# A pre-norm decoder layer on eight cores: first block by tiles, loads and calls reordered, a normalisation on another engine

### What does this kernel compute?

```python
x = x + attn(layernorm(x))       # 16 heads of 32, rotary embedding on Q and K, softmax, @ W_o.T
x = x + ctx_attn(layernorm(x))   # gelu(h @ ctx.T) @ ctx, ctx of 77 rows
x = x + ffn(layernorm(x))        # w = sign(weights); clip((h @ w.T) * scale + bias, -100, 100)

def layernorm(x, eps=1e-5):
    return (x - mean(x)) / sqrt(var(x) + eps)
```

### What does the change do?

- Block 0: each of the four tiles gets its own variance, inverse root and normalisation, and is turned as soon as it is normalised, into four PSUM banks (before: one inverse root for all four, and turning by column chunks into two banks).
- Loads: the weights of K go ahead of block 1, the first tables ahead of blocks 2 and 3; the keys of chunk 0 are loaded in four blocks, each after its own store, and the late weights ahead of the keys of chunk 1.
- The calls of VectorE and ScalarE in the first stage are put in another order.
- Half 0's two normalisations of two tiles each go from GpSimd to ScalarE, later by three steps of the loop. The early part of half 1's output product is split over steps 110 and 116 (before: both chunks at step 110).

```diff
-ROOT_LAG = 1
-EARLY_OUT = TAIL_AT["ctx", 0][-1] + 1
+NORM_LAG = 5
+EARLY_OUT = (110,116)
+FIRST_PRODUCTS = 0
...
-    def load_keys(self, sp, c):
+    def load_keys(self, sp, c, n=None):
+        at = slice(0, S) if n is None else slice(n * BLK, (n + 1) * BLK)
...
-                src = self.k_scr[half, row:row + HC * EH, :].rearrange("(h r) s -> r h s", r=EH)
-                sp.dma_start(self.ks[c % 3][r0:r0 + EH, :, :], src).then_inc(self.ks_in[c % 3], 16)
+                src = self.k_scr[half, row:row + HC * EH, at].rearrange("(h r) s -> r h s", r=EH)
+                sp.dma_start(self.ks[c % 3][r0:r0 + EH, :, at], src).then_inc(self.ks_in[c % 3], 16)
...
-        AHEAD = {1: (4, 4, 5, 7), 2: (8, 9, 12, 12), 3: (14, 15, 16, 16)}
+        AHEAD = {1: (4, 6, 6, 7), 2: (8, 9, 10, 11), 3: (15, 15, 16, 16)}
...
+        def turn_bank(n, c):
+            return V_BANKS[c] if n == 0 else T_BANKS[c % 2]
...
+                def load_key_block(n):
+                    sp.wait_ge(stored[0], STORES * (JOBS.index((1, n, 0)) // 2 + 1))
+                    stacks.load_keys(sp, 0, n)
...
                 first_block()
-                sp.dma_start(ident[:, :], ident_in).then_inc(id_in, 16)
+                first_weights()
                 load_x(1)
-                first_weights()
                 load_weights(0)
+                load_tables(0)
                 load_x(2)
                 load_x(3)
-                load_tables(0)
                 load_weights(2)
                 load_tables(1)
                 load_tables(2)
+                load_key_block(0)
                 load_tables(3)
                 load_queries()
-                load_keys(0)
+                load_key_block(1)
+                load_key_block(2)
+                load_key_block(3)
+                load_late()
                 load_keys(1)
-                load_late()
...
+                def variance_first(t):
+                    dve.wait_ge(aggr, t + 1)
+                    dve.tensor_scalar(var[:, 0, t:t + 1], mv[:, 0, t, 1:2], EPS, None, ALU.add).then_inc(var0_ok, 1)
...
                 def normalise_first(t):
-                    dve.wait_ge(rstd_ok, 1)
+                    dve.wait_ge(rstd0_ok, t + 1)
...
+                def turn_first():
+                    for t in range(TB):
+                        pe.wait_ge(normed, t + 1)
+                        for c in range(CH):
+                            ins = pe.transpose(ps[:, turn_bank(0, c), t * P:(t + 1) * P], xin[:, 0, t, c * P:(c + 1) * P], ident[:, :])
...
+    def normalise_first_half(self, act, k, t):
+        n = self.number(0, k, t)
+        act.wait_ge(self.aggr, n + 1)
+        act.activation(self.shift[:, 0, t:t + 1], self.mv[:, t, 0:1], ACT.Copy, scale=-1.0).then_inc(self.negated, 1)
+        act.wait_ge(self.negated, n + 1)
+        act.wait_ge(self.rstd_ok, n + 1)
+        act.activation(self.shift[:, 1, t:t + 1], self.shift[:, 0, t:t + 1], ACT.Copy, scale=self.rstd[:, t:t + 1]).then_inc(self.shift_ok, 1)
...
+        act.activation(self.xh[:, t, :], self.xr[:, t, :], ACT.Identity, bias=self.shift[:, 1, t:t + 1], scale=self.rstd[:, t:t + 1])\
+            .then_inc(self.normed, 1)
...
-                    if s == EARLY_OUT:
+                    if s in EARLY_OUT:
+                        c = EARLY_OUT.index(s)
                         for use in last_wo:
-                            tl.attention_out(pe, use, range(CH - 2))
+                            tl.attention_out(pe, use, range(c, c + 1))
...
-                            if s == TAIL_AT[stage, 0][t] + TAIL_LAG + ROOT_LAG:
+                            if s == TAIL_AT[stage, 0][t] + TAIL_LAG + 1:
                                 tl.inverse_root(pool, 0, n, t)
-                                tl.normalise(pool, 0, n, t)
```

More of the change, by code:

```diff
@@ L359, in project @@
         tab_in = [sem(f"tab_in{i}", st) for i in range(2)]
+        fill = pair[:, 0, 0, 0, :]
+        fill_ok = sem("fill_ok", st)
+        var0_ok, rstd0_ok = sem("var0_ok", st), sem("rstd0_ok", st)
         stats, aggr, var_ok, power_ok, rstd_ok, shift_ok = (sem(n, st) for n in ("stats", "aggr", "var_ok", "power_ok", "rstd_ok", "shift_ok"))
@@ L413, in first_block @@
                         sp.dma_start(xin[:, 0, t, :], x_t[0][:, t, :]).then_inc(x0_in[t], 16)
+                        if t == 0:
+                            sp.dma_start(ident[:, :], ident_in).then_inc(id_in, 16)
                 def first_weights():
@@ L475, in shifts @@
                     p = n % 2
-                    dve.wait_ge(rstd_ok, n + 1)
+                    dve.wait_ge(rstd_ok, n)
                     dve.scalar_tensor_tensor(shift[:, p, :], mv[:, p, :, 0], -1.0, rstd[:, p, :], ALU.mult, ALU.mult).then_inc(shift_ok, 1)
@@ L505, in low_pair @@
                     dve.tensor_tensor(pair[:, p, 1, :, :], prod[:, p, EC:OC + 1, :], pair[:, p, 0, :, :], ALU.subtract).then_inc(plo, 1)
+                dve.memset(fill, 1.0).then_inc(fill_ok, 1)
                 stat_of(0, 0)
+                aggregate(0, 0)
                 stat_of(0, 1)
+                variance_first(0)
                 stat_of(0, 2)
-                aggregate(0, 0)
                 aggregate(0, 1)
+                aggregate(0, 2)
+                variance_first(1)
+                variance_first(2)
@@ L512, in _ @@
+                normalise_first(0)
                 stat_of(0, 3)
-                aggregate(0, 2)
                 aggregate(0, 3)
-                variance(0)
-                normalise_first(0)
                 normalise_first(1)
+                variance_first(3)
                 normalise_first(2)
                 normalise_first(3)
-                stat_of(1, 0)
                 low_weights(1, 0)
                 low(0, 0)
+                low_weights(1, 1)
+                low(0, 1)
+                stat_of(1, 0)
@@ L523, in _ @@
                 stat_of(1, 1)
-                low(0, 1)
-                low_weights(1, 1)
                 low_weights(1, 2)
                 aggregate(1, 0)
+                low(0, 2)
+                stat_of(1, 2)
+                aggregate(1, 1)
+                aggregate(1, 2)
                 low_weights(1, 3)
-                stat_of(1, 2)
-                low(0, 2)
+                stat_of(1, 3)
+                aggregate(1, 3)
                 low_weights(0, 0)
-                stat_of(1, 3)
@@ L533, in _ @@
-                aggregate(1, 1)
+                variance(1)
                 low(0, 3)
-                aggregate(1, 2)
-                aggregate(1, 3)
+                shifts(1)
                 low_weights(0, 1)
-                variance(1)
+                low_weights(0, 2)
+                times_cos(0)
                 stat_of(2, 0)
+                times_sin(0, 0)
                 aggregate(2, 0)
-                low_weights(0, 2)
-                shifts(1)
                 stat_of(2, 1)
+                low_weights(0, 3)
@@ L544, in _ @@
+                times_sin(0, 1)
+                aggregate(2, 1)
                 stat_of(2, 2)
[L545 to L555, removed]
                 times_cos(1)
                 low(1, 0)
-                stat_of(3, 1)
@@ L559, in _ @@
-                aggregate(3, 1)
[L560 to L565, removed]
-                aggregate(3, 2)
[L567 to L571, removed]
+                aggregate(2, 2)
+                stat_of(2, 3)
+                aggregate(2, 3)
+                variance(2)
@@ new lines, in _ @@
+                times_sin(1, 0)
+                stat_of(3, 0)
+                shifts(2)
+                times_sin(1, 1)
+                low_pair(0)
+                low(1, 1)
+                aggregate(3, 0)
+                stat_of(3, 1)
+                stat_of(3, 2)
+                times_cos(2)
+                times_sin(2, 0)
+                low(1, 2)
+                low_pair(1)
+                aggregate(3, 1)
+                times_sin(2, 1)
+                low(1, 3)
+                stat_of(3, 3)
@@ L572, in _ @@
+                aggregate(3, 2)
                 aggregate(3, 3)
-                low_pair(1)
+                low(2, 0)
+                times_cos(3)
                 variance(3)
-                low(1, 3)
-                times_cos(3)
+                low_weights(2, 0)
+                shifts(3)
                 times_sin(3, 0)
-                shifts(3)
+                low_pair(2)
                 times_sin(3, 1)
-                low_pair(2)
-                low(2, 0)
                 times_cos(4)
+                low(2, 1)
@@ L583, in _ @@
                 times_sin(4, 0)
+                low(2, 2)
                 low_pair(3)
-                low(2, 1)
                 times_sin(4, 1)
+                low(2, 3)
                 times_cos(5)
@@ L589, in _ @@
                 times_sin(5, 1)
-                low(2, 2)
-                low(2, 3)
+                low_weights(2, 1)
                 low_pair(4)
-                low_weights(2, 0)
                 times_cos(6)
```

(111 more changed lines are left out.)

9 lines of the change are left out of this document (4 added, 5 removed).

### What did one profiled run look like?

How to read it: one execution, slowest core, us unless ns; L and a number is a source line. 1 busy time by engine, 2 the same in 40 slices (tenths; PEclk the granted TensorE clock), 3 DMA queues, 4 the chain that set the end, 5 groups by cost and what they waited for, 6 DMA issues and landing times.

```text
span 398.1 us, 7239 instructions; the slowest of 8 cores (390.5 to 398.1 us)
## 1 busy us (share of the span) xinstructions
PE 354.7 (89%) x2873; PEld 177.9 (45%) x2873; DVE 294.3 (74%) x356; ACT 207.7 (52%) x369; POOL 261.1 (66%) x127
## 2 busy tenths in 40 slices
PE   0796998999799989999999999999989996889883
PEld 0342454444243445554545555555544562444342
DVE  3877989971399557778879899798886853379866
ACT  1353673233014167667756767667654684667040
POOL 7013543429006449988999999999998795899210
PEclk9998999999899999999999999999999996999999
DMA  8994266978992059400570000000000000000101
GB/s 209 251 255 150 82 171 107 195 174 118 132 249 83 0 70 135 150 2 2 78 84 2 0 2 3 2 2 2 0 2 2 1 3 2 2 0 2 53 2 53
DMA packets 17513, 28.14 MB, mean 71 GB/s; under 512 B 1899, under 2 KB 10619, under 8 KB 16968
## 3 DMA queue, kind: packets, MB, share of 16 engines
q1 hardware_dynamic: 11720, 22.44, 28.6%
q10 hardware_dynamic: 5760, 5.25, 4.7%
HBM read 21.35 MB, written 6.29 MB: 69 GB/s over the span
## 4 chain that ended last, share of the span: by engine, by line
PE 37%; DVE 10%; POOL 6%; issue 5%; DMA 3%; ACT 2%; SPq 1%; ACTq 0%; POOLq 0%; DVEq 0%
PE ps L1256 11%; PE ps L1234 10%; PE ps L298 9%; POOL psum_p L1487 4%; PE ps L1243 3%; DVE rmax L314 3%; DMA ks<-k_scr 3%; PE ps L982 2%; DVE y L1148 1%; DVE rc L1407 1%; DVE psum_d L1396 1%; PE ps L991 1%; SPq L272 1%; ACT od L1331 1%; DVE aT L1413 1%
## 5 line engine op out<-in xcount | busy, mean ns | idle before, releaser
L314 DVE TENSOR_REDUCE rmax<-ps 128x2 f32<-128x1024 f32 x128 | 150.1, 1215 | 41.9 <-PE ps L298 41.7
L1487 POOL TENSOR_TENSOR psum_p<-psum_p,pr 128x1024 f32<-128x1024 f32 x69 | 164.7, 2386 | 18.0 <-ACT pr L1353 10.1
L1353 ACT ACTIVATE pr<-ps 128x512 f32<-128x512 f32 x256 | 139.8, 600 | 70.4 <-PE ps L1234 67.8
L1234 PE MATMUL ps<-qs,ks 97*128 97x256 f16 x512 | 87.0, 275 | 3.1 <-ACT pr L1353 1.8
L298 PE MATMUL ps<-ks,qs 96*128 96x512 f16 x256 | 77.3, 383 | 5.8 <-DMA ks<-k_scr 3.5
L1256 PE MATMUL ps<-pr,v_all 128*32 128x256 f32 x1024 | 72.7, 387 | 2.4 <-ACT od L1331 2.4
L1234 PEld LDWEIGHTS ps<-qs,ks 97*128 97x128 f16 x512 | 44.6, 97 | 57.0 <-issue 15.4
L845 POOL TENSOR_TENSOR prod<-prod 128x1024 f32<-128x1024 f32 x10 | 24.7, 2470 | 39.1 <-DVE prod L499 39.1
L669 PE MATMUL ps<-wvT,xT 128*128 128x512 f16 x192 | 46.6, 385 | 0.0
L653 PE MATMUL ps<-xT,wkT 128*128 128x512 f16 x192 | 44.5, 389 | 1.1 <-DVE xT L481 1.1
L1256 PEld LDWEIGHTS ps<-pr,v_all 128*32 128x32 f32 x1024 | 26.8, 109 | 28.0 <-ACT pr L1353 10.1
(11 more groups left out here) (100 smaller groups left out, 338.1 us busy)
## 6 DMA issues: line engine op xcount, KB each, us to landing
ks<-k_scr SPq DMA_DIRECT2D x24, 256.0 KB, 10.9
k_scr<-pair ACTq DMA_DIRECT2D x32, 128.0 KB, 3.0
xin<-in_x SPq DMA_DIRECT2D x3, 1024.0 KB, 9.7
qs<-q_scr SPq DMA_DIRECT2D x12, 128.0 KB, 11.6
xin<-in_x SPq DMA_DIRECT2D x4, 256.0 KB, 4.1
v_all<-in_wk SPq DMA_DIRECT2D x4, 256.0 KB, 9.3
v_all<-in_wq SPq DMA_DIRECT2D x1, 1024.0 KB, 14.1
tab<-in_cos SPq DMA_DIRECT2D x4, 256.0 KB, 8.5
```

What stands on the lines that cost most here:

```text
L314: dve.tensor_reduce(self.rmax[:, use.u % 2, use.h:use.h + 2, use.qt, use.kb], self.ring.slot(use), AX_X, ALU.max).then_inc(self.ring.freed, 1)
L1234: ins = pe.matmul(ps[:, sc_bank(s, half), i * QH:(i + 1) * QH], ks[c % 3][:, h, k * P:(k + 1) * P], qs[:, f, c * HC + h, :], start=True, s ...
L1353: act.activation(pr[:, s % NP, half, :], ps[:, sc_bank(s, half), :], ACT.Exp, scale=SM_SCALE).then_inc(ex, 1)
L1487: pool.tensor_tensor(acc, first, pr[:, s % NP, :, :].rearrange("p a n -> p (a n)"), ALU.add).then_inc(ps_p, 1)
```

### How fast was the old version?

| | |
|---|---|
| median of 3 runs | 398.39 us |
| profiled execution, its own time | 400.2 us |
| its span on the slowest core | 398.1 us |
| TensorE busy | 354.7 us (89%) |
| VectorE busy | 294.3 us (74%) |
| GpSimd busy | 261.1 us (66%) |
| ScalarE busy | 207.7 us (52%) |
| mean granted TensorE clock, cores | 0.974 to 0.992 |

### What was expected?

TensorE carries most of the time and waits in three places; ending waits at the start, keys and units 6 and 7 gives 5 + 2.5 + 5 = 12.5 us, so 386 us, range 379.5 to 393 us.

### Faster or slower?

New time over old: 1.031, so slower.

| | before | after |
|---|---|---|
| median | 398.31 us (397.95 to 398.63, 4 executions) | 410.99 us (410.63 to 411.39, 4 executions) |
| ratio, 95% interval | | 1.031 (1.029 to 1.034) |
| profiled execution, own time | 400.2 us | 410.63 us |
| its span on the slowest core | 398.1 us | 408.5 us |
| TensorE busy | 354.7 us (89%) | 376.6 us (92%) |

The change makes the kernel 3.1% slower. Every execution of this first timing (the four of the median and two more, of 409.61 and 410.73 us) had cores with a low clock on at least one die, and the ratio is taken from the executions in which both dies had them.

A forecast was written before the change was run, and what follows sets the result against it.

The forecast's parts named there:

- The strongest way to the other side: ScalarE waits for GpSimd's late inverse root, short key rows choke DMA: 4 us lost each, about 401 us; slower had 0.07.
- Start and keys: First stage and keys of chunk 0: TensorE's waits there end sooner, 5 us and 2.5 us.
- the earlier first products and tables: First stage: 3 us for the first product, 3 us for the tables, 5 us of these 6 kept as VectorE is nearly full.
- the key wait: Keys of chunk 0: TensorE's 2.9 us wait should go with three of four key blocks loaded ahead, 2.5 us.
- End part, 5 us: Units 6 and 7: normalisations leave GpSimd and the early output product is split, 5 us of 8.3 us taken.

### Why was the prediction wrong, and where it was right?

The prediction was 386 us, in a range of 379.5 to 393 us, with 0.88 on faster; the kernel took 410.99 us in place of 398.31 us.

**The main cause: a lower TensorE clock.** In the change's trace cores 2, 3, 6 and 7 run for about 160 us at a granted clock of 0.81 (from 18.5 us on cores 2 and 3, from 56 us on cores 6 and 7) and end at 405.5 to 408.5 us; cores 0, 1, 4 and 5 run the same program at 1.00 there and end at 387.4 to 390.4 us. That is 19.6 us between core 2 (407.6 us) and core 0 (388.0 us). It is less than 158 us x 0.19 = 30 us; a part of the rest was taken up by waits, as TensorE waited 6.1 us from 20 to 178 us on core 0 and 2.0 us on core 3. The loss arises inside that stretch: core 2 starts the attention 14.2 us later (147.5 against 133.3 us), is done with its first unit 18.9 us later (181.0 against 162.1 us), and that gap grows by only 0.7 us until the end. The change had such cores in 11 of 12 executions on two occasions, the kernel before in 5 of 42, and the change's one execution without them took 392.34 us.

**What brings it on.** Shown, in few executions of each kernel: the odds of a fall come with the new start, and in it the new order of calls is needed together with at least one of two pieces, block 0 by tiles or the new order of loads. With the old start, and only the new key loads and end part, no core fell in 4 executions (393.25 us). With the old order of VectorE's and ScalarE's calls, but block 0 by tiles and the new loads, none fell in 8 (393.4 and 394.7 us), 4 of them on the same chip as the change with its 5 of 6. With just one of the two pieces as before, cores fell in 4 of 6 and 6 of 10. With the new order but both pieces as before, none fell in 8 (397.0 us); this is the weakest of the runs, as it was on a chip on which the change itself did not run, and one small load was put back with the pieces.

Not shown: what in the joint activity of the engines starts a fall. Holding the first product back by some 5 us left 3 falls in 10, so the early first product is not all of it. How long TensorE is busy in the first stage does not sort the kernels either: from 10 to 60 us it was 43.3 to 46.0 us on the cores of before, 41.8 to 43.6 us with the old order of calls (none of 4 fell beside the change), and 39.5 to 43.8 us with the old order of loads (6 of 10 fell), each traced in an execution without a fall. That these falls are a current limit, as the Trainium skill's "TensorE: Matmul & The Clock Gate" tells of a like level in Part 1, is argued from the level alone.

**The step that failed: the clock taken as given.** The forecast added up waits that end sooner, and had no term for a change of TensorE's clock. In the profile page of before the granted clock read 9 tenths or more in all but three of 40 slices, and the forecast carried that over. The missing term measured 17 to 19 us on the slowest core, more than all the gains forecast. It does not follow from less waiting as such: the key blocks with the end part, and the change with the old order of calls, also ended waits, and took 393.3 to 394.7 us without a fall. The strongest way to the other side that it named, ScalarE held up and keys late in short pieces (401 us), did not happen in the keys: their wait is gone, from 2.0 to 3.4 us on four cores to nothing; nor in the end part, where core 0 of the change shows no wait of ScalarE for GpSimd.

**Start and keys, 5 + 2.5 us: near in sum, wrong in the shares.** The forecast gave 5 us to the earlier first products and tables and 2.5 us to the key wait. On six cores before, the attention started at 138.0 to 142.7 us (mean 140.1); on the change's four cores at full clock at 131.9 to 135.4 us (mean 133.4): 6.7 us against 7.5 us forecast. But the key blocks (with the new end part) alone give 134.0 to 136.5 us on the same six cores, mean 135.4, so 4.7 us is theirs, more than the 2.9 us wait (why more was not traced), and the start adds 2.0 us. The two errors nearly cancel, which is luck. The start's parts gained nothing by themselves: with the keys loaded whole, TensorE waited 7.9 us for them on core 0 and the time was 404.6 to 409.2 us without a fall; and with the old order of calls, but block 0 by tiles, the new loads and the key blocks, the attention started at 136.2 us on the mean of the same six cores, no sooner than the 135.4 us with the old start.

**End part, 5 us: mis-sized, it measured about 1 us.** The forecast was that moving the normalisations off GpSimd and splitting the early product take 5 us out of the last units. The windows view from the end of unit 4 on, cut at the ends of units 5 and 6, core 0 of before and core 0 of after:

```profile
271.80:305.10 33.30, 30.95 (x299) 15.88 (x298) 26.22 (x28) 18.20 (x35) 30.08 (x16) 1.00 0.01 2
305.10:336.20 31.10, 27.14 (x302) 15.13 (x300) 18.82 (x27) 22.41 (x43) 26.52 (x13) 1.00 0.01 2
336.20:390.50 54.30, 41.89 (x352) 21.04 (x351) 39.00 (x57) 23.32 (x47) 27.03 (x18) 0.97 0.05 20
```

```profile
267.10:302.40 35.30, 32.73 (x299) 16.34 (x298) 26.33 (x28) 18.41 (x35) 28.05 (x15) 0.95 0.01 2
302.40:331.90 29.50, 26.45 (x296) 14.43 (x294) 18.75 (x27) 24.75 (x50) 24.51 (x12) 1.00 0.01 2
331.90:388.00 56.10, 44.38 (x358) 22.12 (x357) 41.33 (x57) 25.64 (x53) 21.34 (x16) 0.97 0.05 20
```

GpSimd is freed (27.03 to 21.34 us in the last row). The middle stretch gets 1.6 us shorter, as TensorE's one long wait for GpSimd's low part, 3.2 us before, is gone from it. The first gets 2.0 us longer: TensorE pauses near 284 us, and its granted clock then reads 0.50, the 1.2 GHz level, for about 3 us (0.95 in the mean of the row). The last gets 1.8 us longer: the second half of the early product now lies in it (TensorE 41.89 to 44.38 us), VectorE, which the forecast took to set that stretch, has no less to do (39.00 to 41.33 us), and TensorE's wait for the normalised rows only changes its engine, as ScalarE makes them four steps of the loop later than GpSimd did (`NORM_LAG` 5 against `ROOT_LAG` 1; core 0, before and after):

```profile
PE ps L991 <- POOL xh L1112: 1.4, 1, 1.4
PE ps L1037 <- ACT xh L1132: 1.6, 1, 1.6
```

One core says little here, as such dips of the clock come to some cores and not to others. Over all eight cores the three stretches took 118.6 to 123.2 us before (mean 120.5 us) and, in the change's execution without a fall, 118.5 to 121.1 us (mean 119.8 us); with the old start and the new end part the mean is 119.3 us. The middle one went from 31.1 to 34.0 us to 29.4 us on every core, and the last from 54.3 us to 55.3 to 56.4 us.

So at full clock the change is worth 6 to 8.5 us (392.34 us, one execution, against 398.31 us and, beside it, a median of 400.85 us), about half to two thirds of the 12.5 us forecast, and the low clock costs 17 to 19 us (409.7 and 411.0 us against 392.3 us).

### What carries over to other kernels?

When a tuned kernel on all cores gets slower after waits were removed, compare the cores before the engines: equal programs with unequal spans and clocks point to the clock, and the profile page of the slowest core alone hides what the change gained. A forecast for a kernel like this one, with TensorE near 90% busy on all eight cores, needs a term for a lower clock with a chance of its own, and a change to the order of work is tested in several executions: a fall comes in some executions and not in others, and the order moved its odds (5 of 42 before, 11 of 12 with the change, 0 of 8 with the change but the old order of calls). Of the parts, the one that let a load start when its own data was ready paid (393.25 us with the old start, the end part included), and relieving an engine gave about 1 us of 5, as the wait moved to the engine that took the work over.

### What did the runs show of the hardware?

The granted clock has a third level here, 0.81 of full speed, beside 1.00 and the dips to 0.50 after idle time (0.50 from 286 to 288 us on core 0 of the change, after TensorE was busy for 2.92 us of the 5 from 280 us on). It came to pairs of neighbouring cores (here 2 and 3, 6 and 7; in other executions one pair alone, or both pairs of a die), and stayed for about 160 us in each traced fall: 18.5 to 179 us, 56 to 215 us, and 58 to 218 us with block 0 turned as before. It ended while TensorE was busy (2.00 of 2 us from 178 to 180 us on core 3); why it ends there is open. A few executions lost more: 432.8 us for the change with two cores at a mean clock of 0.85, and 439.1 and 440.0 us for the kernel before at 0.84; none of these was traced, so a longer fall and a deeper one cannot be told apart.
